# An attention and feed-forward block on eight cores: row maxima transposed alone in two halves, three steps less lag, gapless rows, and weights copied on the chip

**Profiler page.** How to read it: one execution, slowest core, us unless ns; L and a number is a source line. 1 busy time by engine, 2 the same in 40 slices (tenths; PEclk the granted TensorE clock), 3 DMA queues, 4 the chain that set the end, 5 groups by cost and what they waited for, 6 DMA issues and landing times.

```text
span 174.5 us, 2919 instructions; the slowest of 8 cores (171.6 to 174.5 us)
## 1 busy us (share of the span) xinstructions
PE 149.3 (86%) x932; PEld 104.7 (60%) x932; DVE 126.1 (72%) x471; ACT 112.8 (65%) x220; POOL 73.3 (42%) x113
## 2 busy tenths in 40 slices
PE   3979879570998999999999989799999998999920
PEld 3939745460664567566557455465578786787900
DVE  4468699965458979889775996639849738567881
ACT  3932599771379787877677676667555297874810
POOL 8358607999322141413206493425744380202020
PEclk9999999998589999999999999999999999999985
DMA  4899102099810020202002000000000000000102
GB/s 124 170 285 315 30 0 60 20 235 221 253 42 18 2 60 4 60 0 60 4 6 58 0 4 0 0 0 4 0 0 0 0 4 0 0 2 0 60 4 64
DMA packets 4384, 9.46 MB, mean 54 GB/s; under 512 B 912, under 2 KB 2320, under 8 KB 4368
## 3 DMA queue, kind: packets, MB, share of 16 engines
q1 hardware_dynamic: 3216, 5.78, 12.2%
q0 software_dynamic: 576, 2.88, 6.5%
q10 hardware_dynamic: 576, 0.59, 1.4%
HBM read 6.89 MB, written 0.52 MB: 42 GB/s over the span
## 4 chain that ended last, share of the span: by engine, by line
PE 47%; ACT 19%; DVE 12%; issue 8%; DMA 5%; POOL 4%; ACTq 1%; SPq 1%; POOLq 1%; DVEq 0%
PE banks L618 9%; PE banks L583 8%; PE banks L599 7%; PE banks L650 7%; PE banks L651 6%; DMA alone_all<-kT_flat 5%; PE banks L503 3%; ACT work L848 3%; DVE banks L1117 3%; PE banks L497 3%; ACT alone_all L948 2%; DVE work L1174 2%; DVE work L1171 1%; ACT probs L822 1%; PE banks L525 1%
## 5 line engine op out<-in xcount | busy, mean ns | idle before, releaser
L1117 DVE CUSTOM_DVE_ANT_0 banks<-banks,later 128x128 f32<-128x128 f32 (+3 forms) x128 | 59.4, 517 | 14.3 <-PE banks L583 14.3
L822 ACT ACTIVATE probs<-banks 128x512 f32<-128x512 f32 (+1 forms) x88 | 45.8, 560 | 14.1 <-PE banks L599 14.1
L583 PE MATMUL banks<-alone_all,qT_all 128*128 128x512 f32 (+1 forms) x88 | 39.0, 451 | 6.6 <-DMA alone_all<-kT_flat 4.2
L451 POOL TENSOR_SCALAR_AFFINE_SELECT probs<-probs 128x512 f32<-128x512 f32 x32 | 20.2, 638 | 45.0 <-ACT probs L822 44.9
L599 PE MATMUL banks<-qT_exp,alone_all 128*128 128x128 f32 (+3 forms) x128 | 34.7, 329 | 1.2 <-issue 0.8
L583 PEld LDWEIGHTS banks<-alone_all,qT_all 128*128 128x128 f32 x88 | 16.9, 193 | 24.1 <-DVE rowmax L1117 12.9
L599 PEld LDWEIGHTS banks<-qT_exp,alone_all 128*128 128x128 f32 x128 | 22.6, 193 | 4.4 <-issue 1.9
L618 PE MATMUL banks<-probs,v_sb 128*32 128x128 f32 (+3 forms) x256 | 22.9, 454 | 0.9 <-POOL probs L451 0.5
L377 POOL TENSOR_TENSOR rstd<-veps,neg_half 128x4 f32<-128x4 f32 x8 | 8.5, 1062 | 27.0 <-DVE veps L1039 27.0
L1117 DVE DVE_READ_ACCUMULATOR2_ANT rowmax<- 128x1 f32 x128 | 17.8, 139 | 0.0
L651 PE MATMUL banks<-alone_all,w_hi 128*128 128x512 f32 (+1 forms) x48 | 16.5, 357 | 0.0
(11 more groups left out here) (127 smaller groups left out, 262.2 us busy)
## 6 DMA issues: line engine op xcount, KB each, us to landing
ffn_f<-ffn_w SPq DMA_DIRECT2D x4, 704.0 KB, 10.0
w_hi<-ffn_w POOLq DMA_DIRECT2D x4, 704.0 KB, 10.1
alone_all<-kT_flat SPq DMA_DIRECT2D x28, 64.0 KB, 2.0
out<-x_sb SPq DMA_DIRECT2D x4, 128.0 KB, 1.9
x_sb<-x SPq DMA_DIRECT2D x1, 256.0 KB, 5.0
wqkv<-qkv_w ACTq DMA_DIRECT2D x1, 192.0 KB, 3.0
qkvb<-qkv_b ACTq DMA_DIRECT2D x1, 192.0 KB, 4.4
x_sb<-x ACTq DMA_DIRECT2D x1, 128.0 KB, 2.8
```

The source lines that it names most:

```text
L451: nc.gpsimd.affine_select(out=diag, in_=diag, compare_op=ALU.is_ge, fill=0.0, base=0, pattern=[[0, PER], [1, P]], channel_multiplier=-1).t ...
L583: nc.tensor.matmul(banks[:, BANK_S + n % SRING, 0:len(heads) * nk], qT_max[:, u % 2, qt * P:nk], kT[:, u % KRING, heads[0]:heads[-1] + 1, ...
L822: nc.scalar.activation(probs[:, kt, heads[0]:heads[-1] + 1, 0:nq], banks[:, BANK_E + n % ERING, 0:len(heads) * nq].rearrange("p (h n) -> p ...
L1117: last = nc.vector.tensor_tensor_reduce(score, score, later[:, (TILES - 1 - qt) * P:], 1.0, MASKED, ALU.add, ALU.max, rowmax[:, b, qt, hea ...
```

**Old kernel.**

| what | value |
|---|---|
| time, median of 3 runs | 176.07 us (175.93 to 176.12) |
| span of the profiled execution, slowest core | 174.5 us |
| spans of the 8 cores | 171.6 to 174.5 us |
| TensorE busy | 149.3 us, 86% |
| VectorE busy | 126.1 us, 72% |
| ScalarE busy | 112.8 us, 65% |
| GpSimd busy | 73.3 us, 42% |
| chain that ended last | TensorE 47%, ScalarE 19%, VectorE 12%, issue 8%, DMA 5%, GpSimd 4% |

**Reference program.**

```python
qkv = x @ qkv_w.T + qkv_b                      # of the normalised x
q, k = apply_rope(q, cos, sin), apply_rope(k, cos, sin)
scores = einsum('bhid,bhjd->bhij', q, k) * HD ** -0.5
scores = where(causal, -inf, scores)
out = einsum('bhij,bhjd->bhid', softmax(scores), v)
x = x + layernorm(out @ proj_w.T + proj_b)
h = silu(lin(layernorm(x), w1)) * lin(layernorm(x), w2)
h = gelu(lin(h, h1)); h = gelu(lin(h, h2))
x = x + layernorm(lin(h, w3))
```

**Patch.**

- The row maxima are no longer columns of the q rows. They get a small buffer of their own with 8 columns for each tile (high and low part for each of 4 heads), and are transposed alone into 8 rows under the 96 rows of the transposed q, which then serves both for the maxima and for the exponentials. The k blocks have -1 in the matching two rows of each head, so the sign is no longer applied to the maxima.
- The maxima are taken in the order of tiles 3, 2, 1, 0 and are split and transposed in two halves: tiles 2 and 3 ("m", split at lag 8, transposed at lag 10) and tiles 0 and 1 ("n", split at lag 11, transposed at lag 13). GpSimd does the splits in place of VectorE.
- The exponentials' lag falls from 15 steps to 12, with all lags behind it.
- Rows of heads have 24 columns without a gap; the constants that filled the gap go, and a head mask is made by GpSimd in place of VectorE.
- The float32r copy of the weights is made from the float32 copy on the chip, on SyncE's queue, one piece behind the k blocks of units 2, 3, 4 and 5.
- The sums of the weights' low bits on ScalarE move from steps 1 to 10 to steps 14 to 52, their test from step 18 to 60.
- The rotations of the second batch entry on GpSimd move from steps 0, 0, 17, 21 to steps 0, 12, 15, 22. Work on the first entry's projection and norm moves 3 steps ahead, the gates of the feed-forward part start one step sooner.

```diff
--- before.py
+++ after.py
...
@@ -46,39 +48,40 @@
 
 UNITS = BATCHES * GROUPS
 
-MAX_BANKS = [(qt, tuple(range(h, h + n))) for qt, n in ((0, 4), (1, 2), (2, 1), (3, 1)) for h in range(0, PER, n)]
+MAX_BANKS = [(qt, tuple(range(h, h + n))) for qt, n in ((3, 1), (2, 1), (1, 2), (0, 4)) for h in range(0, PER, n)]
 EXP_BANKS = [(kt, tuple(range(h, h + n))) for kt, n in ((3, 4), (2, 2), (1, 1), (0, 1)) for h in range(0, PER, n)]
 STEPS = len(MAX_BANKS)
 MAX_END = STEPS * UNITS
 
-EXP_LAG = 15
-M_LAG = 13
-PV_LAGS = (23, 3), (23, 2), (25, 1), (29, 0)
-ROWS_LAG, TURN_LAG, NORM_LAG = 30, 31, 31
+MAX_HALVES = (slice(2, 4), 8), (slice(0, 2), STEPS)
+EXP_LAG = 12
+M_LAGS = 10, 13
+PV_LAGS = tuple((EXP_LAG + lag, kt) for lag, kt in ((8, 3), (8, 2), (10, 1), (14, 0)))
+ROWS_LAG, TURN_LAG, NORM_LAG = EXP_LAG + 15, EXP_LAG + 16, EXP_LAG + 16
 END = MAX_END + EXP_LAG
 ERING, SRING = 3, 3
 BANK_E, BANK_S, BANK_F, BANK_O = 0, ERING, ERING + SRING, ERING + SRING + 1
 F_BANKS = (BANK_F, BANK_E + ERING - 1)
 EARLY = 12
 LEAVE_AHEAD = 1
-KRING = 3
+KRING = QRING = 3
 PAIR = 2
 HALF_ROWS = ROWS // PAIR
 V_COLS = PER * ROWS + HALF_ROWS
 MAIN_STEPS = MAX_END + 3
 
 
-ON0_STEP, PROJ0_STEP, Y0_STEPS, XT0_STEP = 66, 71, (74, 75, 76), 95
-GATE_STEPS = (97, 99, 101, 102)
+ON0_STEP, PROJ0_STEP, Y0_STEPS, XT0_STEP = 63, 68, (71, 72, 73), 95
+GATE_STEPS = (96, 97, 98, 99)
 SCALES_STEP = 35
-FLAG_STEP = 18
-
-HIGH_STEPS = (6, 7, 8, 9)
-LOW_SUMS = (1, 2, 3, 5, 6, 7, 9, 10)
+FLAG_STEP = 60
+
+HIGH_AFTER = (2, 3, 4, 5)
+LOW_SUMS = (14, 19, 25, 30, 36, 41, 47, 52)
 
 LAST_K_STEP, LAST_Q_STEP = 0, 2
 
-ROPE_STEPS = (0, 0, 17, 21)
+ROPE_STEPS = (0, 12, 15, 22)
 Q_STEPS, K_STEPS = (24, 25, 26, 27), (28, 29, 30, 31)
 
 
@@ -114,7 +117,8 @@
 
     put(3, "k1")
     for u in range(UNITS):
-        put(STEPS * u + M_LAG, f"m{u}")
+        for half, lag in enumerate(M_LAGS):
+            put(STEPS * u + lag, f"{'mn'[half]}{u}")
     for u in range(1, UNITS):
         put(STEPS * u - 4, f"q{u}")
         if u > 1:
@@ -184,16 +188,18 @@
         kT_flat = sb("kT_flat", [P, TOKENS], F32R)
         alone_all = sb("alone_all", [P, KRING * PER * TOKENS], F32R)
         head_mask = sb("head_mask", [P, PER])
-        qT_all = sb("qT_all", [P, 2 * TOKENS], F32R)
-        qT_exp = sb("qT_exp", [P, 2, TOKENS], F32R)
-        qrows = qrows_all[:].rearrange("p (b t h r) -> p b t h r", b=BATCHES, t=TILES, h=HEADS)
-        qrows_c = qrows_all[:].rearrange("p (b t c) -> p b t c", b=BATCHES, t=TILES)
-        krows = krows_all[:].rearrange("p (t h r) -> p t h r", t=TILES, h=HEADS)
-        krows_c = krows_all[:].rearrange("p (t c) -> p t c", t=TILES)
+        max_mask = sb("max_mask", [P, PER])
+        max_rows = sb("max_rows", [P, TILES, MAX_ROWS], F32R)
+        qT_all = sb("qT_all", [P, QRING * TOKENS], F32R)
+        used = TILES * HEADS * HEAD_ROWS
+        qrows = qrows_all[:, 0:BATCHES * used].rearrange("p (b t h r) -> p b t h r", b=BATCHES, t=TILES, h=HEADS)
+        qrows_c = qrows_all[:, 0:BATCHES * used].rearrange("p (b t c) -> p b t c", b=BATCHES, t=TILES)
+        krows = krows_all[:, 0:used].rearrange("p (t h r) -> p t h r", t=TILES, h=HEADS)
+        krows_c = krows_all[:, 0:used].rearrange("p (t c) -> p t c", t=TILES)
 
 
         kT = alone_all[:].rearrange("p (r a n) -> p r a n", r=KRING, a=PER)
-        qT_max = qT_all[:].rearrange("p (r n) -> p r n", r=2)
+        qT = qT_all[:].rearrange("p (r n) -> p r n", r=QRING)
 
 
         v_sb = sb("v_sb", [P, BATCHES, TILES, GROUPS, V_COLS])
...
@@ -346,9 +353,15 @@
                 if u >= KRING:
                     sp.wait_ge(e_full, STEPS * (u - KRING + 1))
                 for head in range(PER):
-                    r = slice(ROWS * head, ROWS * (head + 1))
+                    r = slice(HEAD_ROWS * head, HEAD_ROWS * (head + 1))
                     sp.dma_start(kT[r, u % KRING, head, :].bitcast(F32),
                                  kT_flat[r, :].bitcast(F32)).then_inc(alone_in[u % KRING], 16)
+                if u in HIGH_AFTER:
+
+                    n = HIGH_AFTER.index(u)
+                    piece = slice(n * W_CUT, (n + 1) * W_CUT)
+                    sp.wait_ge(w_in[n], 16)
+                    sp.dma_start(w_hi[:, piece].bitcast(F32), ffn_f32[:, piece]).then_inc(w_hi_in[n], 16)
             for n in range(2 * BATCHES):
 
                 b, tiles = n // 2, slice(n % 2 * half, (n % 2 + 1) * half)
@@ -419,8 +432,23 @@
                                         ALU.subtract).then_inc(gelu_lo, 1)
 
 
+            nc.gpsimd.memset(max_mask[:], 0.0).then_inc(max_mask_made, 1)
             nc.gpsimd.memset(v_sb[:, 0], 0.0).then_inc(consts_made, 1)
+            for row in range(2):
+
+                pool.wait_ge(max_mask_made, row + 1)
+                nc.gpsimd.affine_select(out=max_mask[:], in_=max_mask[:], compare_op=ALU.not_equal, fill=-1.0,
+                                        base=-QK_ROWS - row, pattern=[[-2, PER]],
+                                        channel_multiplier=1).then_inc(max_mask_made, 1)
             inverse_root("in0")
+            nc.gpsimd.memset(head_mask[:], 1.0).then_inc(head_mask_made, 1)
+            pool.wait_ge(head_mask_made, 1)
+            nc.gpsimd.affine_select(out=head_mask[:], in_=head_mask[:], compare_op=ALU.is_ge, fill=0.0, base=0,
+                                    pattern=[[-HEAD_ROWS, PER]], channel_multiplier=1).then_inc(head_mask_made, 1)
+            pool.wait_ge(head_mask_made, 2)
+            nc.gpsimd.affine_select(out=head_mask[:], in_=head_mask[:], compare_op=ALU.is_ge, fill=0.0,
+                                    base=HEAD_ROWS - 1, pattern=[[HEAD_ROWS, PER]],
+                                    channel_multiplier=-1).then_inc(head_mask_made, 1)
             pool.wait_ge(consts_made, 2)
             nc.gpsimd.memset(ones_col[:, 0], 1.0).then_inc(consts_made, 1)
 
@@ -432,15 +460,27 @@
             pool.wait_ge(v_cleared, 1)
             nc.gpsimd.memset(ones_col[:, 1], 1.0).then_inc(consts_made, 1)
 
-            def weights_high(n):
-
-                piece = slice(n * W_CUT, (n + 1) * W_CUT)
-                pool.wait_ge(w_in[n], 16)
-                pool.dma_start(w_hi[:, piece], ffn_w[:, piece]).then_inc(w_hi_in[n], 16)
+            def split_max(u, half):
+
+                b, g = divmod(u, GROUPS)
+                tiles, banks_of = MAX_HALVES[half]
+                src = rowmax[:, b, tiles, PER * g:PER * (g + 1)]
+                hi, lo = max_rows[:, tiles, 0:MAX_ROWS:2], max_rows[:, tiles, 1:MAX_ROWS:2]
+                n = 4 * u + 2 * half
+                pool.wait_ge(s_reduced, STEPS * u + banks_of)
+                if u:
+
+                    before = f"{'mn'[half]}{u - 1}"
+                    pool.wait_ge(f_full[f_bank(before)], f_uses(before))
+                nc.gpsimd.tensor_copy(hi, src).then_inc(max_split, 1)
+                pool.wait_ge(max_split, n + 1)
+                nc.gpsimd.tensor_tensor(lo, src, hi.bitcast(F32), ALU.subtract).then_inc(max_split, 1)
 
             for s in range(END):
-                if s in HIGH_STEPS:
-                    weights_high(HIGH_STEPS.index(s))
+                for half, (_, banks_of) in enumerate(MAX_HALVES):
+                    u = at_lag(s, banks_of)
+                    if u is not None:
+                        split_max(u, half)
                 for kt in range(TILES):
 
                     last_bank = max(n for n, (k, _) in enumerate(EXP_BANKS) if k == kt)
...
@@ -536,15 +578,17 @@
                         parts = parts[0] if kind == "q" else parts[1]
                     pe.wait_ge(hi_ready, parts)
                     pe.wait_ge(lo_ready, parts)
-                    pe.wait_ge(rows_cleared, 1)
                     source = qrows_c[:, batch] if kind == "q" else krows_c
-                    transposes(name, lambda t: source[:, t, g * P:(g + 1) * P])
-                elif kind == "m":
-                    u = int(arg)
-                    batch, g = divmod(u, GROUPS)
-
-                    pe.wait_ge(max_split, 2 * (u + 1))
-                    transposes(name, lambda t: qrows_c[:, batch, t, g * P:(g + 1) * P])
+                    transposes(name, lambda t: source[:, t, g * QK_ROWS:(g + 1) * QK_ROWS])
+                elif kind in ("m", "n"):
+
+                    half = "mn".index(kind)
+                    tiles = MAX_HALVES[half][0]
+                    pe.wait_ge(max_split, 4 * int(arg) + 2 * (half + 1))
+                    for t in range(tiles.start, tiles.stop):
+                        last = nc.tensor.transpose(bank[0:MAX_ROWS, t * P:(t + 1) * P].bitcast(F32R), max_rows[:, t, :],
+                                                   ident_r[:])
+                    last.then_inc(f_full[b], 1)
                 elif kind == "on":
                     pe.wait_ge(o_normed, GROUPS // PAIR * (int(arg) + 1))
                     transposes(name, lambda t: o_tok[:, t, :])
@@ -580,15 +624,21 @@
                 if n >= SRING:
                     pe.wait_ge(s_reduced, n - SRING + 1)
```

(97 more changed lines are left out.)

**Outcome.** New time over old: 1.060, so slower.

| | before | after |
|---|---|---|
| time, median | 176.09 us (175.93 to 176.49) | 186.72 us (186.57 to 187.23) |
| ratio, 95% interval | | 1.060 (1.057 to 1.064) |
| span of the profiled execution, slowest core | 174.5 us | 184.9 us |
| TensorE, VectorE, ScalarE, GpSimd busy | 149.3, 126.1, 112.8, 73.3 us | 155.5, 122.5, 120.1, 77.6 us |

The account below looks back on a forecast made before the run. Bound early by transfer of k blocks beside the weight copies, in the even part by TensorE. Sum: 176.1 - 4.2 - 1.5 - 1.5 + 2.1 + 0.3 = 171.3 us, range 168.3 to 174.3 us.

Parts of the forecast that it names:

- The weight copies no longer delay the k blocks: Early in the kernel, TensorE's 4.2 us wait for k blocks goes, and 1.5 us of slow clock behind it.
- Three steps less lag: Steps of 0.86 us, three fewer of lag: 2.6 us at most, counted as 1.5 us gained because of the tail.
- The norm chain ahead of unit 6's split: GpSimd's 4.7 us norm chain, from step 73, delays the split TensorE wants at step 76: about 2.1 us new wait.
- The moved sums: Sums on ScalarE, now in stretches where it is busy 7.82 of 9.50 us, cost perhaps 0.3 us.
- The way to a slower result: Splits wait behind GpSimd's other work, holding TensorE 0.6 us each, 16 times, 9.6 us: 180.9 us; chance of slower 0.05.

**Why the prediction was wrong.**

The forecast was 171.3 us, faster than the 176.1 us before; measured were 186.7 us. The main cause is the place of the splits of the row maxima in GpSimd's queue. GpSimd does its work in program order, TensorE too, so a split of 0.4 us holds TensorE for as long as what GpSimd has ahead of it: 4.43 us behind the first entry's norm chain, 2.65 us behind two rotations and 0.96 us behind a first rotation. Three runs show it. With the norm moved behind the two splits of that unit the changed kernel took 179.3 us, 7.4 us less. With the splits alone moved to GpSimd in the kernel before, that one took 185.8 us, 9.7 us more. And with the splits back on VectorE the changed kernel took 180.6 us, 6.2 us less. That the engines run in parallel streams of their own, tied only by semaphores, is also what the Trainium skill says ("Trainium Architecture — The Big Picture", section "Inside one NeuronCore"); the trace agrees, with GpSimd working 4.66 of 5.00 us while TensorE works 0.57 us.

Step by step:

- **The weight copies no longer delay the k blocks; a wait of 4.2 us goes, and 1.5 us of slow clock with it.** The wait was right, the size too large for the slowest core, and the gain was not to be seen. Made alone in the kernel before, this part took 172.9 us, 3.1 us less, not 5.7 us. The slow clock was wrongly tied to that wait: with the wait gone the granted clock of the slowest core was 0.59 and 0.50 from 33 to 43.6 us, and in the kernel before two cores (0 and 4) had stood at 0.57 and 0.53 from 33 to 38 us, ahead of the wait. On four cores of the run with this part alone the clock stayed at 1.00, and one of them started step 28 at 45.5 us against 51.6 us on the slowest core before, 6.1 us sooner; but the time is that of the slowest core. In the changed kernel the rotations that were moved to steps 12 and 15 took the wait's place: GpSimd was busy 9.47 of 12.00 us from 30 to 42 us, and step 22 started only 1.9 us sooner than before; with the splits on VectorE it started 5.2 us sooner. The old steps of the rotations were not tried by themselves.
- **Three steps less lag are worth 1.5 us.** It isn't to be seen in the changed kernel: from step 87 to the first gate matmul it took 8.5 us (117.3 to 125.8 us) against 8.9 us (106.7 to 115.6 us), so 0.4 us. What the lag is worth alone was not tried.
- **The norm chain ahead of unit 6's split costs 2.1 us.** This was the step that failed. The cause was named, but at two sevenths of its size: moving the chain away gave 7.4 us. Two errors lie in it. First, the slack of three steps (2.6 us) was counted from the step in the program, but GpSimd started the chain at 99.83 us, when VectorE's part of it was done, and TensorE started the step that wants the split at 99.84 us. The three steps that TensorE runs ahead of VectorE had eaten all of the slack. Second, only the wait was priced, not the clock behind it, although the kernel before had shown it: behind its wait for the k blocks it had run 6.0 us at a granted clock of 0.54. Here 9.0 us followed at 0.51. With TensorE kept busy by 32 idle transposes in that wait the kernel took 182.7 us, so 4.0 us of the 10.6 us are this clock. The Trainium skill says that the clock gate halves TensorE's clock by default and that activity lifts it ("TensorE: Matmul & The Clock Gate", section "What's actually happening"); by that rule, too, the transposes alone should bring the clock back, and the trace agrees (1.00 in place of 0.51).
- **The moved sums cost 0.3 us.** For the sums alone this was not far off, but their test, which moved with them from step 18 to step 60, had no price. With sums and test at their old steps, on top of the splits on VectorE, the kernel took 177.8 us against 180.6 us, 2.8 us less. Cores whose clock didn't fall start step 60 at 78.3 and 78.2 us in these two runs, so the sums cost nothing up to there; they start step 64 at 81.5 and 83.0 us, and there the trace with the late test has a wait of TensorE of 1.1 us for the test's result (the two share the one side bank). That is 1.5 us for the test. The rest goes with the clock: with the sums late the slowest core stood at 0.50 from 42 to 50 us, with the sums early no core did. Why is open.
- **The way to a slower result was named, with the wrong quantity.** The prediction gave 0.6 us for each of 16 splits, 9.6 us in all, and a chance of 0.05. In fact 13 of the 16 splits passed unnoticed: three waits of TensorE, two of them behind GpSimd's two long chains, make all of the 8.0 us of waits for splits.

The sum as it stands: +7.4 us for the split behind the norm (of which about 4.0 us are clock), about +1.6 us for the split behind the rotations (by how far the kernel with the splits on VectorE leads at step 44, 65.6 against 67.2 us), +2.8 us for sums and test, -3.1 us for the weight copies: +8.7 us of 10.6 us. These prices were taken on different kernels and needn't add up exactly, and those of 1.6 and 2.8 us are of slowest cores that differ in their clock too. With the splits on VectorE TensorE still waited 1.5 us for GpSimd behind the two rotations, for a mask, and the slowest core ran at 0.50 from 42 to 50 us, as the changed kernel does. The 1.9 us left were not settled. Nor was the tail: with the splits on VectorE the slowest core is 9.2 us ahead of the changed kernel at step 87 and 5.7 us at the end. Of the 3.5 us lost, 1.1 us are lost at full clock as well (from step 87 to the end 68.7 us on core 2 of that run, against 67.6 us in the changed kernel); the rest goes with the clock, 0.74 and 0.50 from 110 to 120 us on the slowest core and 1.00 on core 2, though both have 19 matmul records in the first 5 us. The leaves of 8 rows, the gapless rows and the shorter lag weren't tried by themselves.

**What to carry to other kernels.**

Before a short operation is moved to an engine with idle time, list what that engine has ahead of it in program order at each place where the result is wanted, and count the slack from when its inputs are really there, not from the step number: 42% busy said nothing about two chains of 4.6 and 7.5 us. If an engine must do both, put the short operation that others wait for ahead of the long chain that nobody wants soon; that alone gave back 7.4 us. Price a wait of TensorE with the slow clock behind it, which here came to about as much as the wait itself. And before the gain of an edit is put down to the edit, compare cores of like clock: of the 2.8 us that the early sums and their test gave, 1.5 us are the test, and the rest goes with a stretch at half clock on the slowest core.

**What the runs showed of the hardware.**

- A wait of TensorE of 4.43 us was followed by 9.0 us at a granted clock of 0.51; idle transposes in the wait, which nobody reads, kept the clock at 1.00 and gave 4.0 us.
- TensorE's busy time doesn't show this: it was 9.00 of 9.00 us at either clock, with 36 records against 69.
- The cores of one execution, with the same program, differ in whether the clock falls behind the same wait. With the splits on VectorE all eight had a wait of TensorE of 1.5 us that ended at 40.6 us; from 42 to 50 us two of them stood at 0.50 and six at 0.98 to 1.00, and core 6 started step 36 2.5 us behind core 2. With the norm moved behind the splits, after a wait of 2.6 us, six stood at 0.50 to 0.58 and two at 1.00.
- The time is that of the slowest core, so such a stretch costs as soon as one core falls: with the splits on VectorE, spans of 179.2 us with two low stretches and 174.2 us with neither.
